# A mixture-of-experts loop: each gate is copied beside the tokens, and gathers are issued in another order

### Which function is being tuned?

```python
logits = xf @ gate_w.T                                # 1024 tokens, 64 experts
scores = softmax(logits)
gate_vals, idx = top_k(scores, 6)                     # 6 experts a token
buf = ...                                             # up to 128 tokens for each expert
xe = xpad[buf]                                        # gather: 64 x 128 x 256
h  = silu(xe @ w1.T) * (xe @ w3.T)                    # 176 wide
ye = h @ w2.T
op = ye[fe, pc] * keep
routed = (op * gate_vals).sum(over the 6 experts of a token)
x = x + attention(xn) + routed + shared_expert(xn)
```

### What does the change do?

ScalarE makes one small copy more for each expert: beside the token copy it copies the expert's gate column from the slot to gate_now, four columns of nat_tmp, a scratch tile that the router has done with by then. The scaling reads its gate there. A gather waits for the token copy of the slot's last user (s_xeT) and no more for its scaling (s_y), and GpSimd issues gather e+5 ahead of add e; before the loop it issues five gathers, not four. Line numbers of the changed kernel are 2 to 7 higher.

```diff
--- before.py
+++ after.py
@@ -269,6 +269,9 @@
         kwhole = v3(carve(2 * N, at=gn_at), 2, N)
         wmask = carve(H1 * P).rearrange("p (h n) -> p h n", h=H1)
         assert used[0] <= moe_at, (used[0], moe_at)
+
+        SLOTS = 4
+        gate_now = nat_tmp[:, 0, 0:SLOTS]
 
         PS = [ctx.enter_context(nc.psum_tensor(f"ps{i}", [P, 512], F32)) for i in range(8)]
 
@@ -421,7 +424,6 @@
         LAST = NG - 1
         x1_at = [(), (), (0,), (1, 2, 3)]
         oT_at = [(), (0, 1, 2), (3, 4, 5), (6, 7)]
-        SLOTS = 4
         KR_DMAS = PARTS + PARTS * PARTS
         UNITS = B * TPB * 2
 
@@ -644,7 +646,7 @@
 
             def token_gather(e):
                 if e >= SLOTS:
-                    pool.wait_ge(s_y, e - SLOTS + 2)
+                    pool.wait_ge(s_xeT, e - SLOTS + 1)
                 nc.gpsimd.indirect_dma_start(xe[:, e % SLOTS, :], None, tok_tab,
                                              bass.IndirectOffsetOnAxis(ap=sidx[:, e:e + 1], axis=0))\
                   .then_inc(s_xe[e % SLOTS], 16)
@@ -658,12 +660,12 @@
 
             pool.wait_ge(s_sidx, 1)
             pool.wait_ge(s_tab, 32)
-            for e in range(SLOTS):
+            for e in range(SLOTS + 1):
                 token_gather(e)
             for e in range(E):
+                if e + SLOTS + 1 < E:
+                    token_gather(e + SLOTS + 1)
                 routed_add(e)
-                if e + SLOTS < E:
-                    token_gather(e + SLOTS)
             for half in range(B):
                 rsqrt(1, half)
             pool.wait_ge(s_wm1, 1)
@@ -795,8 +797,9 @@
             nc.scalar.activation(slotr, slots[:, ::-1], ACT.Copy).then_inc(s_slotr, 1)
 
 
-            def tokens_in(e, u):
+            def tokens_in(e, u, gate):
                 act.wait_ge(s_xeTp, e + 1)
+                nc.scalar.activation(gate_now[:, u:u + 1], gate, ACT.Copy)
                 nc.scalar.activation(xeT[:, u % 2, :, :], PS[0][:, 0:D].rearrange("p (c n) -> p c n", c=DC),
                                      ACT.Copy).then_inc(s_xeT, 1)
 
@@ -804,10 +807,12 @@
                 act.wait_ge(s_hp, e + 1)
                 nc.scalar.activation(th[:, u % 2, :], PS[1][:, 0:INTER], ACT.Tanh, scale=0.5).then_inc(s_th, 1)
 
-            def scale_out(e, u, free, gate):
+            def scale_out(e, u, free):
                 act.wait_ge(s_yp, e + 1)
+                act.wait_ge(s_xeT, e + 1)
                 act.wait_ge(s_sc[u % 2], free)
-                nc.scalar.activation(ye[:, u % 2, :], PS[3][:, 0:D], ACT.Copy, scale=gate).then_inc(s_y, 1)
+                nc.scalar.activation(ye[:, u % 2, :], PS[3][:, 0:D], ACT.Copy, scale=gate_now[:, u:u + 1])\
+                  .then_inc(s_y, 1)
 
 
             def exps(g, u):
@@ -839,8 +844,8 @@
                 if g is not LAST and u == 1:
                     place_values(g + 1, group)
                 if g is not LAST or u + 2 < SLOTS:
-                    tokens_in(g * SLOTS + (u + 2), u)
-                scale_out(g * SLOTS + u, u, g * 32 + 16 * (1 + u // 2), gate)
+                    tokens_in(g * SLOTS + (u + 2), (u + 2) % SLOTS, gate)
+                scale_out(g * SLOTS + u, u, g * 32 + 16 * (1 + u // 2))
 
             def oT_copy(t):
                 act.wait_ge(s_oTp, t + 1)
@@ -851,16 +856,18 @@
             act.wait_ge(s_fill, 4)
             gates = xe[:, :, D:TAB].rearrange("p r (g u) -> p r u g", u=SLOTS)
             place_values(0, slice(0, 1), first=True)
-            tokens_in(0, 0)
+            tokens_in(0, 0, gates[:, 0, 0, 0:1])
             tanh(0, 0)
             exps(0, 0)
             exps(0, 1)
-            tokens_in(1, 1)
+            tokens_in(1, 1, gates[:, 1, 1, 0:1])
             with act.Fori(0, LAST) as g:
                 for u in range(SLOTS):
-                    unit(g, u, gates[:, u, u, bass.ds(g, 1)], bass.ds(g + 1, 1))
+                    n = (u + 2) % SLOTS
+                    unit(g, u, gates[:, n, n, bass.ds(g + (u + 2) // SLOTS, 1)], bass.ds(g + 1, 1))
             for u in range(SLOTS):
-                unit(LAST, u, gates[:, u, u, LAST:NG], None)
+                n = (u + 2) % SLOTS
+                unit(LAST, u, gates[:, n, n, LAST:NG], None)
 
 
             act.wait_ge(s_l1c, 64)
```

### What does the profiler show before the change?

How to read it: one execution, slowest core, us unless ns; L and a number is a source line. 1 busy time by engine, 2 the same in 40 slices (tenths; PEclk the granted TensorE clock), 3 DMA queues, 4 the chain that set the end, 5 groups by cost and what they waited for, 6 DMA issues and landing times.

```text
span 607.8 us, 9582 instructions
## 1 busy us (share of the span) xinstructions
PE 454.2 (75%) x2800; PEld 298.8 (49%) x2800; DVE 368.5 (61%) x960; ACT 200.1 (33%) x529; POOL 257.4 (42%) x237
## 2 busy tenths in 40 slices
PE   3846843287888888878878878889489989647866
PEld 1622513145455555545545545458234767536645
DVE  4999999544544444444443554532659867667984
ACT  1545220053334443343433334420165303021122
POOL 3331860215655665555665565632102043022444
PEclk9876985569888888898888999989689999788998
DMA  8430553628887878887887788733400287666502
GB/s 304 163 140 1 163 177 62 201 66 209 203 201 189 213 190 208 208 230 185 204 220 185 197 213 227 192 73 90 173 1 1 52 184 109 107 117 135 133 3 69
DMA packets 60579, 91.09 MB, mean 150 GB/s; under 512 B 23608, under 2 KB 39320, under 8 KB 60120
## 3 DMA queue, kind: packets, MB, share of 16 engines
q1 hardware_dynamic: 47656, 69.51, 41.0%
q0 software_dynamic: 12896, 21.24, 18.0%
HBM read 71.81 MB, written 18.12 MB: 148 GB/s over the span
## 4 chain that ended last, share of the span: by engine, by line
PE 26%; DMA 25%; issue 18%; DVE 15%; POOL 10%; ACT 4%; SPq 1%; ACTq 0%; POOLq 0%; DVEq 0%
PE ps L1431 19%; DMA big<-tok_tab,big 13%; DMA routed<-big 6%; POOL routed L655 6%; DMA big<-kr_dram 4%; POOL big L648 3%; DVE big L1409 3%; PE ps L1436 3%; DVE big L1046 2%; DVE big L1043 2%; DVE big L1050 1%; ACT big L810 1%; DMA big<-in_maa 1%; PE ps L1726 1%; PE ps L1743 1%
## 5 line engine op out<-in xcount | busy, mean ns | idle before, releaser
L1431 PE MATMUL ps<-big 128*128 128x352 f32 (+4 forms) x768 | 228.0, 448 | 2.3 <-ACT big L800 0.9
L1431 PEld LDWEIGHTS ps<-big 128*128 128x128 f32 (+2 forms) x768 | 150.9, 204 | 59.3 <-issue 23.8
L655 POOL DMA_INDIRECT routed<-big x64 | 101.8, 1591 | 127.2 <-ACT big L810 110.2
L648 POOL DMA_INDIRECT big<-tok_tab,big x64 | 63.5, 992 | 42.1 <-DVE big L1117 22.9
L1436 PE MATMUL ps<-cst,big 128*128 128x128 f32 x144 | 30.6, 301 | 57.9 <-DMA big<-tok_tab,big 56.5
L1139 DVE COPY big<-ps 88x256 f32<-88x256 f32 x64 | 26.9, 420 | 76.4 <-PE ps L1550 74.6
L1131 DVE SCALAR_TENSOR_TENSOR big<-big,ps 128x176 f32<-128x176 f32 x64 | 21.6, 338 | 78.3 <-ACT big L805 78.3
L1431 PE MATMUL ps<-xnT,big 128*128 128x512 f32 (+1 forms) x104 | 55.2, 690 | 14.8 <-ACT big L767 12.8
L800 ACT ACTIVATE big<-ps 128x256 f32<-128x256 f32 x64 | 24.5, 383 | 111.5 <-PE ps L1436 111.4
L1436 PEld LDWEIGHTS ps<-cst,big 128*128 128x128 f32 x144 | 17.7, 148 | 76.1 <-DMA big<-tok_tab,big 61.8
L1409 DVE TENSOR_TENSOR big<-ps,big 128x512 f32<-128x512 f32 x64 | 41.8, 677 | 9.3 <-PE ps L1726 9.3
(11 more groups left out here) (199 smaller groups left out, 679.7 us busy)
## 6 DMA issues: line engine op xcount, KB each, us to landing
big<-in_w SPq DMA_DIRECT2D x64, 352.0 KB
big<-in_w SPq DMA_DIRECT2D x64, 176.0 KB
big<-q_dram SPq DMA_DIRECT2D x144, 32.0 KB
big<-kr_dram SPq DMA_DIRECT2D x24, 192.0 KB
big<-kr_dram SPq DMA_DIRECT2D x72, 64.0 KB
big<-lo_tab SPq DMA_DIRECT2D x2, 2048.0 KB, 7.7
kr_dram<-big SPq DMA_DIRECT2D x12, 256.0 KB, 4.5
routed<-big POOLq DMA_DIRECT2D x2, 1152.0 KB, 14.1
```

The source lines that it names most:

```text
L648: nc.gpsimd.indirect_dma_start(xe[:, e % SLOTS, :], None, tok_tab, bass.IndirectOffsetOnAxis(ap=sidx[:, e:e + 1], axis=0))\
L655: nc.gpsimd.indirect_dma_start(routed[e % 2], bass.IndirectOffsetOnAxis(ap=sidx[:, e:e + 1], axis=0), ye[:, e % 2, :], None, compute_op=AL ...
L1431: last = nc.tensor.matmul(o, w, m, start=(n == 0), stop=(n == len(pairs) - 1))
```

### How long did it take before?

| | us |
|---|---|
| median of 3 runs (lowest to highest) | 608.41 (607.96 to 609.22) |
| profiled execution | 609.91 |
| its span, first to last instruction | 607.8 |
| TensorE busy in the span | 454.2 (75%) |
| VectorE busy | 368.5 (61%) |
| GpSimd busy | 257.4 (42%) |
| ScalarE busy | 200.1 (33%) |

### What happened to the run time?

Change in run time: -8.4%.

The changed kernel takes 557.11 us (median of 4 runs, 550.09 to 557.85), the kernel before 608.18 us beside it: a ratio of 0.9157 (95% interval 0.9105 to 0.921). A second measurement gave 553.87 us (6 runs, 551.84 to 557.61) and 0.9173 (0.9111 to 0.9234). The forecast was 552, its range 540 to 580.

A forecast was written before the change was run, and what follows sets the result against it. A circle of waits through token gathers held the expert loop at 4.43 us an expert. Afterwards 3.37 + 0.10 = 3.47; 59 x (4.43 - 3.47) = 56.6 us off 609.91 gives 553.3, less 1.5: 552 us, range 541 to 561.

The forecast's parts named there:

- The circle: Expert loop: token copy, scaling, add, gather and its landing wait on each other, 8.99 us for two experts.
- TensorE's path with the gate copy: Expert loop's next bound: transposes, gate copy, token copy, up product; 13.5 us per group of four, 3.37 an expert.
- The third unit: TensorE's work for a group's third expert, with the long weighted product: taken as 3.46 us.
- the middle between 13.3 and 13.7: Group time taken as 13.5 us; 13.7 if second and fourth units were as slow as the first.
- The DMA queues: Later landings of transfers in the expert loop add 0.10 us an expert, between nothing and 0.17.
- GpSimd keeps up: GpSimd's add and gather need 3.18 us a pair, under 3.37, with 0.2 us of room.
- The add rival: Scaling on ScalarE waits for routed adds to land: 3.72 us an expert, 566 us; chance 0.18.
- The DMA rival: The DMA engines bound the expert loop: 3.85 us an expert, 574 us; chance 0.13.
- The clock: TensorE's granted clock in the loop rises from 0.92 to full once the gaps are gone; inside the 3.37.

The follow-up runs named there:

- no q rows: Changed kernel with the loads of q rows for groups 2 to 15 left out of the expert loop: 547.94 us, 0.9137 of the kernel before.
- the order alone: Kernel before, with GpSimd issuing gather e+4 ahead of add e and the gate still read from the slot: 587.12 us, 0.9703.
- the split: Changed kernel with three of nine q-row loads left behind the first expert's weights and six moved behind the second's: 557.95 us, 0.9346 of the kernel before.
- the extra load: Changed kernel loading 88 KB of each expert's up weights a second time: 571.81 us, 0.9388; same load in the kernel before: 610.71 us.
- the gate copy alone: Kernel before, plus the gate copy and earlier slot release, gathers still issued behind the adds: 611.66 us, 1.0142.

### Why was the prediction right?

**The circle was the bound, and the change takes it away.** Right. Waits for gathers are gone, and each half of the change alone shows why both are needed: without the order GpSimd holds the gather behind the add, without the gate copy the gather holds the add behind a scaling.

**The next bound is TensorE's path with the gate copy, 13.5 us a group.** The path was right. The sum came out (3.23 + 3.19 + 3.87 + 3.19 = 13.48 with no q rows, 3.37 an expert) by terms that were off and cancelled, which is luck. The third unit is 3.87, not 3.46: I had read its duration behind a wait for tokens. Without a wait the first weight load leads its product, by 0.21 us in the group above (306.22 to 306.43); behind the wait both had started at 369.25, the load in the earlier trace rows and the product:

```profile
369.25 0.44 PE L1436 MATMUL ps<-cst,big 128*128 128x128 f32 x2 [1.15 <-DMA big<-tok_tab,big]
```

I had added such a lead for the first unit and not for this one. The other 0.2 is a wait that the gather had covered: the weighted product stands 0.18 us idle for the four small copies on ScalarE (L828, at 307.00). The trace before held a third unit without a wait for tokens, with the lead (its product starts at 172.98), the 0.18 us and the full 3.87 us, which I did not look for:

```profile
172.77 0.36 PEld L1436 LDWEIGHTS ps<-cst,big 128*128 128x128 f32 x2
...
173.55 1.07 PE L1574 MATMUL ps<-big 128*32 128x512 f32 x8 [0.18 <-ACT big L823]
...
176.64 0.36 PEld L1436 LDWEIGHTS ps<-cst,big 128*128 128x128 f32 x2
```

Two errors the other way made up for these 0.41 us. The gate copy is bare in two units, not three: the first has 0.2 us of other cover. And the middle between 13.3 and 13.7 held 0.2 us for a second and a fourth unit as slow as the first, which they are not (3.01 without the copy). The copy's size, 0.20 predicted, came out as 0.18.

**The DMA queues add 0.10, at most 0.17.** Measured 0.17 and 0.08 in the two executions of the changed kernel (3.535 and 3.445 less 3.369). The size was right; what makes it was not foreseen. I had it as landings that get later by a little everywhere. Most of it sits in the first unit of a group (0.43 of 0.66 us a group, and 0.26 of 0.31), where the weights behind nine q-row loads come due. So it behaves as a deadline and not as a term that adds: with the gate copy off the path and four buffers the units could go at 3.27, and with the q rows they go at 3.54.

**GpSimd keeps up at 3.18 a pair.** Right; where nothing else waits, adds follow one another at 3.18 to 3.20 us, and this is the next bound, close behind.

**The add rival** (0.18) showed in part: 11 waits, 10.4 us, and landings over 6 us, its sign (up to 7.55 us in the chain of the changed kernel). Taking ScalarE's waits away gained nothing, so it did not set the pace. In the kernel with the order alone it set it.

**The DMA rival** (0.13, 574 us by a fullest share of 0.92) fell as it was put: the share reads 0.97 over 137 to 347 us and the pace is 3.53, not 3.85. Both signs that the prediction gave for it, a share above 0.92 and waits for weights on TensorE (3.3 us), did show, so they don't tell it from the forecast. A weaker form has support: a tenth more bytes, awaited by the up product, cost about 0.2 us an expert now and 0.07 before. **The clock** came as forecast, 0.99 of full, but that the gaps alone had held it down is not borne out (last section).

**What stays open.** Whether the first unit's lateness is made by the time that SyncE takes to issue the nine q-row loads (3.4 to 4.1 us, with the weights in line behind them) or by their bytes. No run takes away one and keeps the other: without q rows both are gone, and the extra load brings both, a third of a us of issuing and 88 KB. With the split, the waits for weights ended and those for q rows came in, so what is issued last is late; that fits either. Not tried: the second expert's weights ahead of the q rows, or the nine loads as fewer, larger ones.

### What carries over to other kernels?

When a wait is taken out of a loop, read the length of the units that it leaves from stretches without that wait, not from one behind it: a wait covers other lateness, here 0.41 us in one unit of four. A slot in a ring is freed by its last reader; if a small copy can make an earlier instruction the last reader, the load may be issued earlier, but only if the queue that issues it doesn't keep it behind something that waits for the old reader. And when edits that each shorten the path bring nothing, compare the units of a group one by one: three of them kept what was gained, and one, with a deadline of its transfers, took it back.

### What was not expected of the hardware?

The share of time that the DMA engines' packets take is no measure of room left. At 0.97 one kernel ran at TensorE's pace (250 GB/s, 3.31 us an expert) and another 0.17 us above its own (254 GB/s, 3.53); at 0.99 the engines moved 267 GB/s.

TensorE's granted clock did not follow from the waits alone. It was 0.92 over the loop before, with 32 waits of up to 2.6 us for gathers, and 0.99 after, on the same instructions of TensorE. But the kernel with the gate copy alone, which waits for gathers as the kernel before does, was granted 0.97 over the stretch of the earlier trace rows, with the same busy time:

```profile
129.00:398.00 269.00, 221.05 (x990) 133.25 (x987) 125.74 (x403) 112.04 (x368) 155.44 (x121) 0.97 0.80 203
```

What made the difference is not shown.
